# A two-layer Mamba scan with an MLP: products placed in other parts of the array, aggregated moments, and another order on four engines

### What is the reference?

```python
# per layer (2 layers), h: (8, 1024, 256)
z, xBC, dt = split(layernorm(h) @ in_w.T, [512, 512 + 640])
dt  = softplus(dt + dt_bias)                    # 8 heads
xBC = silu(causal_conv(xBC, 4 taps) + conv_b)
x, B, C = split(xBC, [512, 512 + 64])           # x: 8 heads of 64
dA  = exp(dt * -exp(A_log))
state = dA_t * state + (dt_t * x_t) outer B_t   # for each token t
y_t   = C_t . state
y = rmsnorm((y + D * x) * silu(z)) * rms_w
h = h + y @ out_w.T
# behind the layers: three MLP blocks over all tokens
```

### Which lines change?

The products of a pair of sequences are issued together, on rows 0 to 63 and 64 to 127: `decays` fills both banks of a now joint `dbank`, and Abs, Exp and `weigh` work both banks in one instruction. `carry` spreads with a 64-column selector to the two halves of the columns and from the two halves of the rows. To that end the heads 4k, 4k + 3 of the state, of the spread decay and of its scaling lie on partitions 0 to 63 and 4k + 1, 4k + 2 on 64 to 127 (`on_half`). `outputs` makes two tiles at a time, and their `carried` products alternate between the four quadrants of the array. The weights of the dt projection stand in a tile of their own with both parts side by side, so that four products do what six did, and VectorE adds the two halves of the result. The moments of the layer norm come from `bn_aggr`, one for each of four row blocks. The lists of TensorE, ScalarE, GpSimd and VectorE have another order. The MLP stage is as before.

```diff
-                passes = [(kd, a, ww) for kd in range(KD) for ww, a in ((whi, uhi), (whi, ulo), (wlo, uhi))]
-                for i, (kd, a, ww) in enumerate(passes):
-                    last = nc.tensor.matmul(front[0][0:NH, :], ww[:, kd, NPROJ - NH:NPROJ], a[:, kd, :],
+                passes = [(kd, a) for kd in range(KD) for a in (uhi, ulo)]
+                for i, (kd, a) in enumerate(passes):
+                    last = nc.tensor.matmul(front[0][0:2 * NH, :], wdt[:, kd, :, :].rearrange("p i h -> p (i h)"), a[:, kd, :],
...
-            def decays(n, q):
-                b, half = q // 2, q % 2
+            def decays(n, k):
+                pair, half = k // 2, k % 2
...
-                wait(pe, m_done, 8 * n + q - 1)
-                rows = slice(ROWS * (b % 2), ROWS * (b % 2) + ROWS)
-                nc.tensor.matmul(dbank[half][:, :], dstat[rows, b // 2, :],
-                                 dmov[rows, b // 2, 4 * half:4 * half + 4, :], start=True, stop=True).then_inc(d_ready, 1)
+                wait(pe, m_done, 4 * n + k)
+                for i in range(2):
+                    rows = slice(ROWS * i, ROWS * i + ROWS)
+                    last = nc.tensor.matmul(dbank[:, i, :], dstat[rows, pair, :], dmov[rows, pair, 4 * half:4 * half + 4, :], start=True, stop=True)
+                last.then_inc(d_ready, 1)
...
+            def carry(n, pair):
+
+                scaled_x, kept_b, scaled_c = known(pe, NB * n + 4), known(pe, n + 1), known(pe, 2 * n + 1)
+                pe.wait_ge(consts_ready, 3)
+                if pair == 0:
+                    pe.wait_ge(dtx_done, scaled_x)
+                    pe.wait_ge(bt_done, kept_b)
                 else:
-                    pe.wait_ge(cs_done, NB * n + b - 1)
-                rows = slice(ROWS * (b % 2), ROWS * (b % 2) + ROWS)
-                moving = dmov[rows, b // 2, :, :].rearrange("r (t o) i -> r t o i", o=2)
-                for odd in range(2):
-                    last = nc.tensor.matmul(mix[b % 2][:, :], sel[rows, odd, :], moving[:, :, odd, :], start=odd == 0, stop=odd == 1)
+                    pe.wait_ge(cs_done, scaled_c)
+                moving = dmov[:, pair, :, :].rearrange("r (k f) i -> r k f i", f=4)
+                for half in range(2):
+                    for i in range(2):
+                        rows = slice(ROWS * i, ROWS * i + ROWS)
+                        last = nc.tensor.matmul(mix[i][HD * half:HD * half + HD, :], sel[rows, :], moving[rows, :, on_half(half), :],
+                                                start=True, stop=True)
                 last.then_inc(ec_ready, 1)
...
             def carried(n, p, t, b):
                 for odd in range(2):
                     half = slice(HD * odd, HD * odd + HD)
-                    made = nc.tensor.matmul(ybank[t % 2][half, b * P:(b + 1) * P], state[p][half, b, t, :], cs[half, b, t, :],
+                    rows = slice(HD, 2 * HD) if (odd + t) % 2 else slice(0, HD)
+                    made = nc.tensor.matmul(ybank[t % 2][half, b * P:(b + 1) * P], state[p][rows, b, t, :], cs[rows, b, t, :],
                                             start=False, stop=True, skip_group_check=True)
...
+                for b in range(NB):
+                    last_first = carried(n, p, first, b)
+                    last_second = carried(n, p, second, b)
...
-                nc.scalar.activation(dbank[q % 2][:, :], dbank[q % 2][:, :], ACT.Exp, scale=-1.0).then_inc(d_exp, 1)
+                nc.scalar.activation(dbank[:, :, :], dbank[:, :, :], ACT.Exp, scale=-1.0).then_inc(d_exp, 1)
...
+                nc.vector.tensor_tensor(m[:, at, heads, :], dbank[:, :, :].rearrange("p b (h i) -> p b h i", i=P),
+                                        gm[:, at, :].unsqueeze(2).broadcast_to([P, 2, NH // 2, P]), ALU.mult).then_inc(m_done, 1)
```

The new order of TensorE for one item, cut to the lines that moved:

```diff
                     project_conv(n + 1, 0)
-                turn_x(n, p, 0)
-                    turn_dt(n + 1)
-                decays(n, 4)
                     result(n - 1, layer_of(n, layer, -1), 1)
-                    project_conv(n + 1, 1)
+                turn_x(n, p, 0)
+                decays(n, 2)
+                    turn_dt(n + 1)
                 turn_x(n, p, 1)
                 turn_x(n, p, 2)
-                decays(n, 5)
-                decays(n, 6)
+                    project_conv(n + 1, 1)
                 turn_x(n, p, 3)
-                    project_conv(n + 1, 2)
                 turn_b(n, p)
                 carry(n, 0)
+                decays(n, 3)
+                    project_conv(n + 1, 2)
                 carry(n, 1)
-                decays(n, 7)
                     project_conv(n + 1, 3)
-                carry(n, 2)
-                carry(n, 3)
                 outputs(n, p, 0)
-                outputs(n, p, 1)
-                outputs(n, p, 2)
                     project_conv(n + 1, 4)
-                    sum_da(n + 1)
                 new_state(n, 0)
                 new_state(n, 1)
-                outputs(n, p, 3)
+                    sum_da(n + 1)
+                outputs(n, p, 1)
...
                     decays(n + 1, 0)
-                    decays(n + 1, 1)
                     scores(n + 1, 1 - p)
                     turn_u(n + 2, p)
-                result(n, layer, 0)
-                    decays(n + 1, 2)
-                    decays(n + 1, 3)
                 square_sums(n)
+                result(n, layer, 0)
+                    decays(n + 1, 1)
                     project_dt(n + 2)
```

More of the change, by code:

```diff
@@ L40 @@
 NPROJ = 2 * DI + 2 * NS + NH
+NMAIN = NPROJ - NH
 SEQ, LEN = 8, 1024
@@ L83, in constants @@
                     c[row, C_MASK + h * P:C_MASK + (h + 1) * P] = -1 if dup else 1
[L84 to L87, removed]
+                    c[row, C_SEL:C_SEL + HD] = 1 - dup
                     c[row, C_COL + 0] = dup
@@ L135, in ends_sequence, with known, on_half @@
     return isinstance(n, int) and n % ITEMS >= ITEMS - GROUPS
+def known(eng, value):
+    return value if isinstance(value, int) else eng.to_reg(value)
+def on_half(half):
+    return slice(1, 3) if half else slice(0, 4, 3)
 MOMENTS = ("sum2", "gap", "within", "gap2", "spread", "mean")
@@ L241, in mamba_layers @@
         front = [bank(f"front{i}") for i in range(2)]
-        dbank = [bank(f"dbank{i}") for i in range(2)]
+        dbank = ctx.enter_context(nc.psum_tensor("L_dbank", [P, 2, 512], F32))
         ybank = [bank(f"ybank{i}") for i in range(2)]
-        mix = [bank(f"mix{i}") for i in range(2)]
+        both = ctx.enter_context(nc.psum_tensor("L_mix", [P, 2, 512], F32))
+        mix = [both[:, i, :] for i in range(2)]
         staged = m[:, :, :, :].rearrange("p b h i -> p (b h i)")[:, 0:C_END - C_MASK]
@@ L477, in new_state @@
                 for b in (2 * s, 2 * s + 1):
[L478 to L481, removed]
+                    values = wx[:, b, :, :].rearrange("p (k f) d -> p k f d", f=4)
+                    for half in range(2):
+                        last = nc.tensor.matmul(mix[s][HD * half:HD * half + HD, (b % 2) * T * HD:(b % 2 + 1) * T * HD],
+                                                bt[:, b, :], values[:, :, on_half(half), :], start=True, stop=True)
                 last.then_inc(st_ready, 1)
@@ L492, in carried, with outputs @@
                     half = slice(HD * odd, HD * odd + HD)
-                    made = nc.tensor.matmul(ybank[t % 2][half, b * P:(b + 1) * P], state[p][half, b, t, :], cs[half, b, t, :],
+                    rows = slice(HD, 2 * HD) if (odd + t) % 2 else slice(0, HD)
+                    made = nc.tensor.matmul(ybank[t % 2][half, b * P:(b + 1) * P], state[p][rows, b, t, :], cs[rows, b, t, :],
                                             start=False, stop=True, skip_group_check=True)
                 return made
[L497 to L500, removed]
+            def outputs(n, p, pair):
+                first, second = 2 * pair, 2 * pair + 1
+                if pair == 0:
+                    pe.wait_ge(m_done, 4 * n + 4)
+                for t in (first, second):
+                    wait(pe, y_skip, T * n + t - 1)
+                    for b in range(NB):
+                        within(n, t, b)
+                if pair == 0:
+                    scaled_c, stated = known(pe, 2 * n + 2), known(pe, 2 * (n - 1))
+                    pe.wait_ge(consts_ready, 3)
+                    pe.wait_ge(cs_done, scaled_c)
+                    wait(pe, state_done, stated)
                     if isinstance(n, int) and n < GROUPS:
                         pe.wait_ge(cleared, 1)
[L503 to L514, removed]
+                for b in range(NB):
+                    last_first = carried(n, p, first, b)
+                    last_second = carried(n, p, second, b)
+                last_first.then_inc(y_ready, 1)
+                last_second.then_inc(y_ready, 1)
             def square_sums(n):
@@ L612, in step @@
                     fold_bias(layer_of(n, layer, 2))
+                result(n, layer, 0)
+                if more:
```

(167 more changed lines are left out.)

100 lines of the change are left out of this document (47 added, 53 removed).

### What does the profiler show before the change?

The page is one execution under the profiler, slowest core; times in us unless marked ns, Lnnn a source line. Parts: engine busy times, 40 slices in busy tenths (PEclk is TensorE's granted clock), DMA queues, the critical chain, the costliest instruction groups (busy, mean ns, idle before and its releaser), DMA issues. The chain is left out here.

```text
span 1933.3 us, 36509 instructions
## 1 busy us (share of the span) xinstructions
PE 1806.9 (93%) x12544; PEld 1375.2 (71%) x12544; DVE 1434.5 (74%) x3135; ACT 1311.9 (68%) x2317; POOL 1184.4 (61%) x1032
## 2 busy tenths in 40 slices
PE   5799999999999999999999999999995699999998
PEld 4577777766777777777776777777763478888887
DVE  4687778887878777777777777777762677777865
ACT  2777776677777775777677776777751177777775
POOL 2466666666666664555555555555542088888886
PEclk9899999999999998999999999999997599999999
DMA  4011111111111111111111111111012311212001
GB/s 144 23 39 39 39 38 38 49 55 43 41 40 38 38 39 39 39 39 39 44 53 51 38 43 38 38 38 38 27 35 69 109 66 42 90 45 88 23 23 45
DMA packets 87272, 91.97 MB, mean 48 GB/s; under 512 B 4928, under 2 KB 82448, under 8 KB 87184
## 3 DMA queue, kind: packets, MB, share of 16 engines
q1 hardware_dynamic: 79360, 79.46, 12.6%
q10 hardware_dynamic: 7824, 11.37, 2.4%
HBM read 57.26 MB, written 25.17 MB: 43 GB/s over the span
## 5 line engine op out<-in xcount | busy, mean ns | idle before, releaser
L860 POOL TENSOR_TENSOR L_xc<-L_xpad,L_vec 128x512 f32<-128x512 f32 x160 | 166.2, 1039 | 421.3 <-ACT L_xpad L659 394.1
L381 PE MATMUL L_front<-L_uhi,L_whi 128*128 128x512 f32 x576 | 247.3, 429 | 13.1 <-DVE L_xc L1078 8.3
L530 PE MATMUL L_mix<-L_wo,L_yg 128*128 128x256 f32 x1024 | 238.4, 387 | 3.2 <-POOL L_yg L852 3.2
L381 PE MATMUL L_front<-L_uhi,L_wlo 128*128 128x512 f32 x576 | 229.7, 399 | 0.0
L381 PE MATMUL L_front<-L_ulo,L_whi 128*128 128x512 f32 x576 | 229.6, 399 | 0.0
L1090 DVE TENSOR_TENSOR L_m<-L_dbank,L_gm 128x512 f32<-128x512 f32 x256 | 175.7, 687 | 69.3 <-ACT L_dbank L699 68.8
L852 POOL TENSOR_TENSOR L_yg<-L_yg,L_sz 128x512 f32<-128x512 f32 x128 | 164.2, 1283 | 85.9 <-DVE L_yg L1105 85.9
L530 PEld LDWEIGHTS L_mix<-L_wo,L_yg 128*128 128x128 f32 x1024 | 191.8, 192 | 34.7 <-issue 7.0
L659 ACT ACTIVATE L_xpad<-L_front,L_pbias 128x512 f32<-128x512 f32 x160 | 108.8, 681 | 132.4 <-PE L_front L381 131.6
L697 ACT ACTIVATE L_dbank<-L_dbank 128x512 f32<-128x512 f32 x256 | 148.8, 581 | 45.1 <-PE L_dbank L437 45.0
L487 PE MATMUL L_ybank<-L_m,L_dtx 128*64 128x128 f32 x2048 | 161.3, 284 | 5.5 <-DVE L_m L1090 5.4
(11 more groups left out here) (172 smaller groups left out, 4683.3 us busy)
## 6 DMA issues: line engine op xcount, KB each, us to landing
h<-L_hres SPq DMA_DIRECT2D x32, 512.0 KB, 3.0
L_hin<-in_x SPq DMA_DIRECT2D x16, 512.0 KB, 4.7
L_hres<-in_x SPq DMA_DIRECT2D x16, 512.0 KB, 3.9
L_cc<-L_xc ACTq DMA_DIRECT2D x64, 128.0 KB, 2.3
L_hin<-h SPq DMA_DIRECT2D x16, 512.0 KB, 4.7
L_hres<-h SPq DMA_DIRECT2D x16, 512.0 KB, 3.8
M_hin<-h SPq DMA_DIRECT2D x16, 512.0 KB, 4.6
M_xin<-in_x SPq DMA_DIRECT2D x16, 512.0 KB, 5.6
```

The source lines that it names most:

```text
L381: last = nc.tensor.matmul(to[:, :], ww[:, kd, tile * P:(tile + 1) * P], a[:, kd, :], start=i == 0, stop=i == len(passes) - 1)
L530: last = nc.tensor.matmul(mix[1 - s][:, (b % 2) * DM:(b % 2 + 1) * DM], yg[:, t, b * P:(b + 1) * P], wo[layer][:, t, :], start=t == 0, sto ...
L860: nc.gpsimd.tensor_tensor(xc[p][:, q, :].rearrange("p (b i) -> p b i", b=NB), xpad[:, q, :, 0:P], vector(layer, "conv_w", q * TAPS, 1).uns ...
```

### How fast was the old version?

| what | value |
|---|---|
| time, median of 3 runs | 1937.06 us (1936.43 to 1937.8) |
| the profiled execution's own time | 1935.07 us |
| its span | 1933.3 us |
| TensorE (PE) busy | 1806.9 us, 93% |
| VectorE (DVE) busy | 1434.5 us, 74% |
| ScalarE (ACT) busy | 1311.9 us, 68% |
| GpSimd (POOL) busy | 1184.4 us, 61% |
| one item in the middle of the first layer (start of one `scores` to the next, 499.85 to 543.80) | 43.95 us |

### What was expected?

TensorE was taken to bound the kernel where the change acts. Savings of 3.5 us an item less about 1.3 us of waits gave 2.2 us, 70 us over 32 items: 1937 to 1867 us, range 1812 to 1928.

### Faster or slower?

Run time went down by 6.0%.

The change takes the median of four runs from 1936.74 us to 1820.08 us, 116.7 us less: a ratio of 0.9397 with a 95% interval of 0.9384 to 0.941. The profiled execution took 1820.12 us for a span of 1818.3 us. From the start of the first `scores` to the start of the last (31 items) the two traces have 1372.7 us (59.3 to 1432.0) and 1262.6 us (57.7 to 1320.3), so 110 us of the gain lie there, 3.55 us an item; in the middle of the first layer an item takes 40.14 us in place of 43.93. The stretch behind the last `scores`, most of it the MLP stage, went from 501.2 to 498.0 us.

A forecast was written before the change was run, and what follows sets the result against it.

The forecast's parts named there:

- Step-size projection from six to four products, 0.46: TensorE's step-size projection: six products become four, starting 0.23 us apart, so 0.46 us an item leaves the queue.
- Decay products, 0.8: TensorE's decay products: all four pairs on different rows run together, about 2.2 us to about 1.4, 0.8 us less an item.
- Spreading products, 1.2: TensorE's spreading products: eight should fit in two groups of about 0.4 us, 1.2 us less an item.
- Carried products, 1.0, half of what four at a time could save, as no row showed four together: TensorE's carried products: four at a time would save 2 us an item if weight loads keep up; 1.0 us counted.
- the sum: Per item of the scan: 3.5 us saved on TensorE's queue less about 1.3 us of new waits, net 2.2 us.
- New waits, 1.3, in front of the two spreadings: First spreading waits about 0.6 us for B's copy, second some 0.7 us for the first's exponential and scaling; about 1.3 us.
- The strongest way to the other side: New orders open 4.5 us of waits an item, carried products gain nothing: +64 us, 2001 us; chance of slower overall 0.11.
- the MLP stage does not change: The MLP stage, a quarter of the time, was said to stay as it was.

### Why the direction was right and the gain too small

The forecast was 1867 us in a range of 1812 to 1928; the time came out at 1820.1 us, inside the range near its lower end.

The main cause of the outcome is where TensorE's products lie in the array and how they are grouped. TensorE was busy 98% of the time in the middle of the first layer before and 97% of the whole scan, so most of what its queue lost, the kernel lost. With the output tiles done one by one again, the decay pairs on the same rows, the spreading at full width and the six-product projection, but all new orders, joint banks and wide instructions kept, the kernel took 1935.7 us: the time before (1934.1 us beside it). So about all of the 116.7 us hangs on the products' placement and number, and what is left of the change, its new waits and 0.70 us an item from issuing the spreading products together among it, comes to nothing on balance. What the orders, the joint banks and the layer norm's moments are worth each by itself was not measured.

Term by term, with what was forecast in us per item of the scan, of which there are 32:

- *Step-size projection from six to four products, 0.46.* Right: 1.38 to 0.94.
- *Decay products, 0.8.* A little small: 2.19 to 1.19, and 0.39 us in the records for a pair, as forecast. With the pairs on the same rows again the queue took 0.84 more and the kernel 1837.8 us, 17.7 us more, or 0.55 an item: a third of it is hidden by waits and neighbours.
- *Spreading products, 1.2.* Near: without idle time 1.88 to 0.82, which is 1.06. The row that the forecast quoted, 0.81 us for four, gives only 0.8 for two groups (0.81 to 0.41 each); the item's other group took 1.23 in the records (below), and with it the 1.2 comes out. At full width again, but with four still issued together, the products took 1.18, so about two thirds of the saving comes from issuing them together and a third from the narrow selector. How much reaches the end alone was not measured.
- *Carried products, 1.0, half of what four at a time could save, as no row showed four together.* This is the step that was mis-sized. Four quadrants do run at once, at twice the rate of two: 32 instructions in 1.04 us, where 16 took 1.02. The queue went from 4.59 (idle time left out) to 2.07. With the tiles one by one it took 4.09, so 2.02 belongs to the four quadrants and 0.50 to the next term. That kernel took 1896.9 us, 76.8 us more and two thirds of the whole gain; 2.02 of the 2.62 us that its item grew by are the quadrants.
- *Not in the sum: the change of shape between 128-row and 64-row products.* Before, the first tile changed after every four instructions, at 0.37 us a group and not 0.26, 0.9 us an item in all; after, the products of a pair of tiles change once, from within to carried. Grouping that tile alone, in the kernel before, gave nothing (1933.9 us against 1936.2): idle time rose by 0.42, in waits for the scaled C that were left in front of within products which do not need it. With the wait behind the within products, as in the kernel with the tiles one by one, the first tile took 2.40 in place of 2.94 and waited 0.28. In the kernel after, the second tile's within products come before the carried ones, and no wait is left there. So grouping pays by as much as the order lets other work stand before the wait.
- *New waits, 1.3, in front of the two spreadings.* Right in size and place for these two: 1.29, by 0.65 and 0.69 in one item. A third of 0.64 came up in front of the decay pair between them, for which the sum had no number, and the kernel before had 0.88 of waits, of which the sum took none off. Idle time as a whole rose by 1.19 (0.88 to 2.07), so that the total came so near to 1.3 is in part luck.
- *Also not in the sum:* products that were not touched grew by about 0.7 us (all others rose by 2.02, of which idle is 1.28), the result's from 6.92 to 7.08 for one, which took 7.08 also with all placements put back. No run tells the cause.

The two groups of spreading products in an item of the kernel before, and the product behind the first:

```profile
519.58 1.23 PE L470 MATMUL L_mix<-L_dmov,L_sel 64*128 64x512 bf16 x4
520.65 0.38 PE L437 MATMUL L_dbank<-L_dmov,L_dstat 64*128 64x512 bf16 x1
...
522.72 0.81 PE L470 MATMUL L_mix<-L_dmov,L_sel 64*128 64x512 bf16 x4
```

The sum was 2.2 us an item; measured are 3.8 in the middle of the first layer and 3.55 over the scan. With 2.0 in place of 1.0 for the carried products it would have been 3.2, 102 us and 1835 us. The strongest way to the other side, 2001 us by 4.5 us of waits with no gain from the quadrants, failed on both halves: waits grew by 1.2 and the quadrants gave their full 2. That the MLP stage does not change held to within 3 us: from the start of the last item's `scores` to the end the kernel took 501.2 us before and 498.0 after.

A rival explanation, wider instructions on ScalarE and VectorE, was tried by itself. A double pass takes 1.01 us against two of 0.58, yet with the pairs of banks worked as two instructions each the kernel took 1830.2 us, 10.1 us more. The item grew by 0.34 us, of which 0.20 is idle time of TensorE.

The Trainium skill, TensorE: Matmul & The Clock Gate, Part 3 (Packing small matmuls), says that products in distinct row or column groups run concurrently, and gives 3.07 times for four row tiles of 32. The trace agrees that they run together; its factor, from two to four tiles of 64x64, is the full two (1.04 us for 32 instructions against 1.02 for 16).

The Trainium skill, TensorEngine Tiling (Array Packing), Key Properties, says that a change of tiling mode drains TensorE. The trace agrees in that a change costs time: 0.37 us and not 0.26 for four instructions between changes. It does not show what the engine does in that time.

### What carries over to other kernels?

Where one engine is busy 98% of a stage, price a change by the distance between starts in its queue, and look for products that fill only a part of the array: move their operands so that neighbours in the queue lie in other rows and columns. Then look at what each saved stretch used to cover, for time that filled a wait returns as that wait unless other work is placed before it, and put each wait in front of the first product that needs it. Undoing several parts at once, in one kernel, shows what the rest of a large change is worth.

### What did the runs show that was not expected?

- Products of another quadrant do not wait their turn. With all carried products of one tile issued ahead of the other's, the second tile's began 0.50 us behind the first's and 0.32 us before the first's last, so half of the sharing came about without any interleaving (1847.1 us against 1896.9 with the tiles kept apart by within products).
- One VectorE instruction on bf16 in SBUF, the first half of the decay operands, took 1.57 to 1.81 us in 14 of the 16 items of the kernel before's first layer, with two GpSimd passes over the residual at work beside it (below). In the second layer of the same kernel, with GpSimd idle beside it, it took 0.69 us. In the kernel after it took 0.76 to 0.89 us in all items but the first, beside two other GpSimd passes. So the long times go with those passes over the residual; why these and not the others was not tried.

```profile
537.82 1.89 POOL L843 TENSOR_TENSOR L_hres<-L_hres,L_mean 128x1024 f32<-128x1024 f32 x1
538.66 1.60 DVE L1044 TENSOR_TENSOR L_dmov<-L_dmovT,L_mask 128x1024 bf16<-128x1024 bf16 x1
539.80 2.22 POOL L846 TENSOR_TENSOR L_hres<-L_hres,L_rstd 128x1024 f32<-128x1024 f32 x1
```
